# A four-layer latent network on eight cores: bf16 maxima, unread matmuls joined, and a rearranged first cross-attention

### Which function is being tuned?

```python
x = x + _L0_xattn_ref(ctx_768, _layernorm(x), mask, ...)   # keys from the context and from the latents, q and k normalised
x = x + _L0_attn_ref(_layernorm(x), ...)
x = x + _L0_ffn_ref(_layernorm(x), ...)
x = x + _L1_xattn_ref(_layernorm(x), ctx_768, Wq, Wk, Wv, Wo, bo)   # 16 heads of 64, softmax over the context
x = x + _L1_attn_ref(_layernorm(x), w_q, w_k, w_v, w_o)             # 16 heads of 64
x = x + _L1_ffn_ref(_layernorm(x), Wg, Wu, Wd)                      # 8 experts, all used
x = x + _L2_xattn_ref(_layernorm(x), ctx_768, ...)
x = x + _L2_attn_ref(_layernorm(x), ...)                            # 16 heads of 8
x = x + _L2_ffn_ref(_layernorm(x), weight)                          # ternary weights, quantised rows
x = x + _L3_xattn_ref(_layernorm(x), ctx_768, ...)                  # top 32 scores, FiLM, S4D convolution, an MLP
x = x + _L3_attn_ref(_layernorm(x), ...)
x = x + _L3_ffn_ref(_layernorm(x), ...)                             # 8 experts, top 2
```

### Which lines change?

Five things change. `fill` is called in more places of layers 3, 4, 6, 7, 8, 9, 10 and 11, counted from 0 (133 more matmuls of 512 bf16 columns). The maxima of the cross-attentions are kept in bf16 and turned by matmuls with a bf16 identity. In the first cross-attention the latents fill their key chunk twice, which drops the zeroing of that buffer and the matmul that masks the padding; the floors of the key sums lie beside the sums, so that one reduction takes both; the low half of the own context is made after the first key fold; loads and some steps of the start are reordered; the two small maximum matmuls sit between groups of key matmuls; the last batch's shift and exponential run in two halves. The products of the S4D kernel are spread as 1, 3 and 4 over layers 5, 6 and 9 in place of 5 and 3 over layers 5 and 9.

```diff
@@ layer_l0_cross
-    mxp, mq = late.take(P)[0:KP], late.take(1)
+    mxp, mq = late.take(P, BF16)[0:KP], late.take(1, BF16)
-        load_T(e, 0)
+        e.wait_ge(setup["x_in"].sem, setup["x_in"](16))
+        load_T(e, 0)
+        e.wait_ge(rows_in[0].sem, 16)
+        load_rows(e, 1)
         e.dma_start(g.w["l0x"][:, first:], g.a["l0x"][:, first:]).then_inc(f["l0_w_late"].sem, 16)
-        load_rows(e, 1)
         load_rows(e, 2)
...
-        p.memset(latT, 0.0).then_inc(f["l0_lat_zero"].sem, 1)
-        e.wait_ge(f["l0_lat_zero"].sem, f["l0_lat_zero"](1))
...
+        def own_low():
             p.tensor_tensor(g.cT_lo, ctxT[0][0:DC, :], g.cT_hi[0:DC, :], ALU.subtract).then_inc(f["l0_own"].sem, 1)
             e.wait_ge(f["l0_own"].sem, f["l0_own"](1))
 
         own_context()
         key_fold(0)
+        own_low()
         scaled(0)
...
-            ln(v.tensor_reduce(ksum, ksq[b % 2].rearrange("p c (h d) -> p c h d", h=2)[:, :, :, 0:32], AX.X, ALU.add))
-            v.tensor_tensor(ksum, ksum, floor[b % 3][:, :, None].to_broadcast([KP, NCH + 1, 2]), ALU.max).then_inc(f["k_sum"].sem, 1)
+            ln(v.tensor_reduce(sf[b % 3][:, :, :, 0], ksq[b % 2].rearrange("p c (h d) -> p c h d", h=2)[:, :, :, 0:32], AX.X, ALU.add))
+            v.tensor_reduce(ksum, sf[b % 3], AX.X, ALU.max).then_inc(f["k_sum"].sem, 1)
...
-        v.tensor_tensor(t, t, mrow[:, None, :].to_broadcast([KP, NCH + 1, P]), ALU.subtract).then_inc(f["s_last"].sem, 1)
+        for part in LAST:
+            n = part.stop - part.start
+            v.tensor_tensor(t[:, part, :], t[:, part, :], mrow[:, None, :].to_broadcast([KP, n, P]), ALU.subtract).then_inc(f["s_last"].sem, 1)
...
+        a.activation(latT[:, :, S:], latT[:, :, 0:S], ACT.Copy).then_inc(f["l0_lat2"].sem, 1)
...
-                    t.matmul(o, latT[:, b, :], wlat[:, b, :], start=True, stop=False)
-                    m = t.matmul(o, padrow, g.ones[0:1, :], start=False, stop=True)
+                    m = t.matmul(o, latT[:, b, :], wlat[:, b, :], start=True, stop=True)
...
-            t.transpose(misc[:, 0:KP], mxp, g.ident[0:KP, 0:KP]).then_inc(f["s_maxT"].sem, 1)
+            t.matmul(misc[:, 0:KP], mxp, g.ident_bf[0:KP, 0:KP], start=True, stop=True).then_inc(f["s_maxT"].sem, 1)
...
-            max_T(b)
             if b + 2 < B:
-                keys(b + 2)
-            if b == B - 2:
-                values(0)
-            max_bcast(b)
+                keys(b + 2, {1: lambda: max_T(b), 3: lambda: max_bcast(b)})
+            else:
+                max_T(b)
+                if b == B - 2:
+                    values(0)
+                max_bcast(b)
@@ cross_attention
-                i = t.matmul(MT[:, P * u:P * u + P], m[b % 2][:, u:u + 1], g.ident, start=True, stop=True)
+                i = t.matmul(MT[:, P * u:P * u + P], m[b % 2][:, u:u + 1], g.ident_bf, start=True, stop=True)
...
+        fill(g, 2, 1)
         values(NBLK - 1)
+        fill(g, 4, 1)
         output(NBLK - 1)
+        fill(g, 9, 1)
@@ layer_l1_self
         ln1["pe"](e)
+        fill(g, 1, 1)
...
+        fill(g, 6, 2)
         pe_T(e, f["b_P0"], 0)
+        fill(g, 4, 2)
         pe_T(e, f["b_P1"], 1)
+        fill(g, 2, 2)
...
-        fill(g, 1, 0)
+        fill(g, 2, 0)
...
-        fill(g, 4, 0)
+        fill(g, 9, 0)
@@ narrow_self
         ln1["pe"](e)
+        fill(g, 1, 6)
...
+        fill(g, 2, 6)
         e.wait_ge(f["n_kT"].sem, f["n_kT"](1))
...
+        fill(g, 8, 6)
         if soft:
...
         pe_T(e, f["n_P1"], 1)
+        fill(g, 2, 5)
...
         i.then_inc(f["n_o"].sem, 1)
+        fill(g, 3, 5)
         e.wait_ge(f["n_rows"].sem, f["n_rows"](1))
         t.transpose(g.ps[:, 2, 0:S], orow, g.ident[0:S, 0:S]).then_inc(f["n_oT"].sem, 1)
+        fill(g, 1, 5)
...
         t.matmul(g.ps[0:S, 3, 0:D], oT, woT, start=True, stop=True).then_inc(f["n_y"].sem, 1)
+        fill(g, 15 if soft else 9, 5)
@@ layer_l2_quant
+        fill(g, 1, 5)
...
+        fill(g, 10, 5)
@@ layer_l3_cross
+        fill(g, 1, 6)
...
+        fill(g, 1, 6)
...
+        fill(g, 4, 6)
...
-        fill(g, 6, 0)
+        fill(g, 14, 0)
@@ pool of layers 5, 6 and 9
-        g.s4["pool_products"](e, range(0, 5))
+        g.s4["pool_products"](e, range(0, 1))
...
+        if layer == 6:
+            e.wait_ge(ln1["ready"].sem, ln1["ready"](1))
+            g.s4["pool_products"](e, range(1, 4))
...
-        g.s4["pool_products"](e, range(5, 8))
+        g.s4["pool_products"](e, range(4, 8))
@@ layer_l3_moe
         ln1["pe"](e)
+        fill(g, 1, 3)
```

More of the change, by code:

```diff
@@ L347, in layer_l0_cross @@
     stats, mv = late.take(6 * NCH)[0:KP], late.take(2 * NCH)[0:KP]
-    floor = [late.take(NCH + 1)[0:KP] for _ in range(3)]
+    sf = [late.take(4 * (NCH + 1)).rearrange("p (c h two) -> p c h two", h=2, two=2)[0:KP] for _ in range(3)]
     lnfloor = late.take(1)
@@ L358, in layer_l0_cross @@
     zsel, zlat = late.take(S), late.take(CW)
-    padrow = late.take(KP)[0:1]
     maskf = tmp.take(KEYS)[0:B]
@@ L368, in layer_l0_cross @@
     first_norm = layernorm(g, g.x, lat, nt=NT, out_T=latT[:, :, 0:S], gain=g.col("l0x_gl"), shift=g.col("l0x_bl"), bank=4, again=True, between=lambda e: (row_stats(e, 0), row_variances(e, 0)))
-    f = flags(g, l0_own=1, l0_zero=1, l0_pool_w=1, l0_w_late=16, l0_lat_zero=1, l0_mask=1, l0_bo=1,
+    f = flags(g, l0_own=1, l0_zero=1, l0_pool_w=1, l0_w_late=16, l0_mask=1, l0_bo=1,
               c_var=B, c_std=B, c_stdT=B, c_stdT_sb=B, c_scaled=B, k_mm=NKS * B, k_sq=NKS * B, k_fold=B, k_sum=B, k_inv=B,
-              s_mm=NGS * B, s_ready=NGS * B, s_max=B, s_maxT=B, s_mq=B, s_mb=B, s_mrow=B, s_shift=B - 1, s_last=1, s_p=B, o_mm=B, o_sb=B)
+              s_mm=NGS * B, s_ready=NGS * B, s_max=B, s_maxT=B, s_mq=B, s_mb=B, s_mrow=B, s_shift=B - 1, s_last=2, s_p=B + 1, o_mm=B, o_sb=B)
     f = steps(g, f, rows_T="l0_wT l0_latT", products="q_mm q_ss l0_F l0_F_lat l0_o0 l0_o1 l0_o2 l0_y1 l0_y2", dve_step="q_max q_ready l0_F_dve l0_norm0 l0_norm1 l0_norm2",
-              act_step="l0_wmean l0_wcentred l0_w_act q_sq l0_latr q_inv l0_F_act")
+              act_step="l0_wmean l0_wcentred l0_w_act q_sq l0_latr l0_lat2 q_inv l0_F_act")
     f.update(flags(g, x_done=1))
@@ L382, in layer_l0_cross @@
     PARTS = ((0, 4, 0, 1), (4, 6, 0, 1), (6, B, 3, 5))
+    LAST = (slice(0, 7), slice(7, NCH + 1))
     def row_stats(e, b):
@@ L454, in pool @@
         ln, p = g.link["pool"], nc.gpsimd
-        p.memset(latT, 0.0).then_inc(f["l0_lat_zero"].sem, 1)
-        e.wait_ge(f["l0_lat_zero"].sem, f["l0_lat_zero"](1))
-        ln = g.link["pool"]
         ln(p.memset(avT, 0.0))
@@ L463, in pool @@
         ln(p.memset(wall[DC:DC + 2, :, :], 1.0))
-        ln(p.memset(padrow, MASKED))
         for i in range(3):
-            ln(p.memset(floor[i][:, LAT:LAT + 1], 64.0e-16))
+            ln(p.memset(sf[i][:, LAT, :, 1], 64.0e-16))
         ln(p.memset(lnfloor, LN_FLOOR))
-        p.memset(padrow[:, 0:S], 0.0).then_inc(f["l0_zero"].sem, 1)
+        p.tensor_copy(g.ident_bf, g.ident).then_inc(f["l0_zero"].sem, 1)
         e.wait_ge(f["l0_zero"].sem, f["l0_zero"](1))
@@ L526, in pool @@
             shift(b)
-        e.wait_ge(f["s_last"].sem, f["s_last"](1))
+        e.wait_ge(f["s_last"].sem, f["s_last"](2))
         g.ffn_prep["pool"](e)
@@ L554, in dve @@
         e.wait_ge(f["l0_zero"].sem, f["l0_zero"](1))
-        variances(1)
+        row_stats(e, 1)
         e.wait_ge(f["q_ss"].sem, f["q_ss"](1))
         v.tensor_scalar(qinv, g.ps[:, 3, :], 64.0e-16, None, ALU.max).then_inc(f["q_max"].sem, 1)
-        row_stats(e, 2)
+        row_variances(e, 1)
         e.wait_ge(f["q_inv"].sem, f["q_inv"](1))
         v.scalar_tensor_tensor(out=qn, in0=g.ps[:, 2, :], scalar=qfac, in1=qinv, op0=ALU.mult, op1=ALU.mult).then_inc(f["q_ready"].sem, 1)
-        row_variances(e, 2)
+        variances(2)
         e.wait_ge(f["l0_F"].sem, f["l0_F"](1))
@@ L567, in dve @@
         i.then_inc(f["l0_F_dve"].sem, 1)
-        row_stats(e, 3)
         key_sums(0)
-        row_variances(e, 3)
         def scores(b, j):
@@ L599, in dve @@
             key_max(b)
+            if b == 0:
+                variances(3)
             if b + 1 < B:
@@ L662, in deviations @@
             ln(a.activation(lnv, mv.rearrange("p (c two) -> p c two", two=2)[:, :, 1], ACT.Ln, bias=g.eps5[0:KP, :]))
-            a.activation(floor[b % 3][:, 0:NCH], lnv, ACT.Exp, bias=lnfloor[0:KP, :])
+            a.activation(sf[b % 3][:, 0:NCH, :, 1], lnv[:, :, None].to_broadcast([KP, NCH, 2]), ACT.Exp, bias=lnfloor[0:KP, :])
             a.activation(std, lnv, ACT.Exp, scale=0.5)
@@ L697, in probs @@
         def probs(b):
-            done = (f["s_shift"].sem, f["s_shift"](b + 1)) if b < B - 1 else (f["s_last"].sem, f["s_last"](1))
-            e.wait_ge(*done)
-            a.activation(s[b % 3], s[b % 3], ACT.Exp).then_inc(f["s_p"].sem, 1)
+            if b < B - 1:
+                e.wait_ge(f["s_shift"].sem, f["s_shift"](b + 1))
```

(35 more changed lines are left out.)

### Where does the old version spend its time?

How to read it: one execution, slowest core, us unless ns; L and a number is a source line. 1 busy time by engine, 2 the same in 40 slices (tenths; PEclk the granted TensorE clock), 3 DMA queues, 4 the chain that set the end, 5 groups by cost and what they waited for, 6 DMA issues and landing times.

```text
span 455.0 us, 7493 instructions; the slowest of 8 cores (451.4 to 455.0 us)
## 1 busy us (share of the span) xinstructions
PE 378.9 (83%) x2800; PEld 276.6 (61%) x2813; DVE 291.2 (64%) x733; ACT 193.3 (42%) x397; POOL 222.3 (49%) x247
## 2 busy tenths in 40 slices
PE   2798999999899879999969798999965436898567
PEld 1467899997744534688847565688853213674334
DVE  2988998888869776655334225655345489936353
ACT  3544455542249561565621433565633241113521
POOL 6955978785760040243449899443412169201000
PEclk9999999999999999999975899999995567999659
DMA  7649885000000005987000000000012000550000
GB/s 177 195 115 253 209 240 158 1 3 1 0 1 0 2 0 179 336 295 243 1 0 1 1 1 1 0 1 1 1 39 113 0 0 0 177 195 0 0 2 3
DMA packets 5797, 33.57 MB, mean 74 GB/s; under 512 B 1233, under 2 KB 2050, under 8 KB 4994
## 3 DMA queue, kind: packets, MB, share of 16 engines
q1 hardware_dynamic: 4992, 32.97, 23.7%
q10 hardware_dynamic: 770, 0.13, 0.2%
HBM read 32.96 MB, written 0.03 MB: 73 GB/s over the span
## 4 chain that ended last, share of the span: by engine, by line
PE 50%; DVE 28%; ACT 8%; issue 5%; POOL 4%; DMA 3%; ACTq 1%; DVEq 0%; POOLq 0%
DVE room L2593 3%; PE banks L864 3%; DVE room L2588 3%; PE banks L799 3%; PE banks L1610 3%; PE banks L1626 2%; PE banks L1630 2%; PE banks L1627 2%; PE banks L1611 2%; PE banks L1612 2%; DMA room<-in_mask_tok 2%; PE banks L1589 2%; PE banks L1894 2%; PE banks L838 2%; PE banks L244 2%
## 5 line engine op out<-in xcount | busy, mean ns | idle before, releaser
L244 PE MATMUL banks<-ctx_hi 128*128 128x512 bf16 x264 | 67.0, 386 | 11.7 <-DVE room L2593 10.2
L1428 POOL TENSOR_TENSOR room<-room 128x768 bf16<-128x768 f32 (+1 forms) x24 | 40.6, 1693 | 70.1 <-ACT room L1467 41.8
L244 PEld LDWEIGHTS banks<-ctx_hi 128*128 128x128 bf16 x277 | 27.2, 104 | 37.7 <-issue 12.3
L1490 DVE TENSOR_REDUCE room<-banks 128x1 f32<-128x512 f32 x64 | 34.8, 584 | 22.6 <-PE banks L1589 22.1
L1466 ACT ACTIVATE room<-banks 128x768 bf16<-128x768 f32 (+1 forms) x32 | 27.7, 864 | 27.9 <-PE banks L1612 26.5
L505 POOL TENSOR_TENSOR room<-room 128x1792 f32<-128x1792 f32 x7 | 23.5, 3357 | 14.1 <-ACT room L695 14.1
L1610 PE MATMUL banks<-room,ctxT_hi 97*128 97x256 bf16 x104 | 28.5, 274 | 0.0
L1611 PE MATMUL banks<-room,ctxT_hi 96*128 96x256 bf16 x104 | 28.4, 273 | 0.0
L1612 PE MATMUL banks<-room,ctxT_lo 96*128 96x256 bf16 x104 | 28.1, 270 | 0.0
L1467 ACT ACTIVATE room<-banks 128x768 f32<-128x768 f32 (+1 forms) x32 | 27.5, 860 | 0.0
L588 DVE TENSOR_REDUCE room<-room 128x128 f32<-128x1792 f32 x8 | 26.7, 3332 | 0.3
(11 more groups left out here) (582 smaller groups left out, 937.2 us busy)
## 6 DMA issues: line engine op xcount, KB each, us to landing
room<-in_moe SPq DMA_DIRECT2D x1, 6144.0 KB, 30.1
room<-in_ctx_rows SPq DMA_DIRECT2D x9, 637.0 KB, 7.1
room<-in_ctx_T SPq DMA_DIRECT2D x8, 624.0 KB, 5.9
room<-in_moe SPq DMA_DIRECT2D x1, 4100.0 KB, 15.1
room<-in_l1s SPq DMA_DIRECT2D x1, 2048.0 KB, 9.4
room<-in_l1x SPq DMA_DIRECT2D x1, 1920.0 KB, 11.8
room<-in_l2x SPq DMA_DIRECT2D x1, 1920.0 KB, 34.8
room<-in_moe_b SPq DMA_DIRECT2D x1, 1024.0 KB, 7.9
```

The source lines that it names most:

```text
L244: g.nc.tensor.matmul(g.ps[:, bank, :], rows[:, 0:P], rows[:, 0:BANK], start=True, stop=True)
L1428: eng.tensor_tensor(pl[k % 3][:, 0:n, :], pf[k % 2][:, 0:n, :], ph[k % 3][:, 0:n, :], ALU.subtract).then_inc(sem, 1)
L1490: v.tensor_reduce(pm[:, u // 4, u % 4:u % 4 + 1], unit_bank(b, u)[:, 0:n], AX.X, ALU.max).then_inc(f["x_red"].sem, 1)
```

### What were the times without the change?

| | before |
|---|---|
| time, median of 2 runs | 459.61 us (457.25 to 461.98) |
| the profiled execution's own time | 456.81 us |
| its span, slowest of the 8 cores | 455.0 us (451.4 to 455.0) |
| PE busy | 378.9 us (83%) |
| PEld busy | 276.6 us (61%) |
| DVE busy | 291.2 us (64%) |
| ACT busy | 193.3 us (42%) |
| POOL busy | 222.3 us (49%) |
| chain that ended last | PE 50%, DVE 28%, ACT 8%, issue 5%, POOL 4%, DMA 3% |

### What was predicted before the run?

It took half-clock TensorE/VectorE chains after 230 us and PE and DVE in the first cross-attention's steady state as bounds. Savings of 16 + 2.5 + 3 + 0.8 + 2 - 3, about 21 us, from 458 gave 437 us (429 to 447).

### Faster or slower?

The kernel now needs 1.1% more time.

| | before | after |
|---|---|---|
| time, median | 457.5 us (10 runs) | 464.24 us (11 runs) |
| ratio after/before | | 1.0114, 95% interval 1.0073 to 1.0155 |
| profiled execution: its own time | 456.81 us | 465.05 us |
| its spans, all 8 cores | 451.4 to 455.0 us | 451.2 to 463.3 us |
| granted TensorE clock, mean of a core | 0.916 to 0.921 | 0.937 to 0.962 |

The account below looks back on a forecast made before the run.

Parts of the forecast that it names:

- lose about 0.4 us in each of 8 batches: First cross-attention: bf16 transposes of the maxima and no padding matmul save PE and DVE this much per batch, 3 us.
- 2 to 3 us at the start: First cross-attention: the low half, 3.14 us on the chain, moves behind the first key fold; 2.5 in the sum.
- 0.8 at the end: First cross-attention: running the last batch in halves gives 0.8 us.
- the 6.3 us forecast: First cross-attention: the sum's terms of 2.5, 3 and 0.8 us taken together.
- The added unread matmuls keep the clock up: Stages after 230 us: matmuls filling TensorE's gaps hold full clock; 16 us over layers 4, 7, 9, 10 and 11.
- less 3 us for those that stand in the way: Deduction of 3 us from the sum for added matmuls that stand in the way of real ones.
- the head of layer 9: Start of layer 9: an estimated 3 us of the 16 us from the added unread matmuls.
- Two us for bf16 maxima in the later cross-attentions: Two later cross-attentions: keeping the maxima in bf16 gives 2 us together.
- The strongest way to the other side: Clock stays at half despite additions; bunches outlast gaps by 1 to 2 us in some eight places; about 462 us.

### Why was the prediction wrong?

The forecast was 437 us (429 to 447) by holding the clock up in layers 4 to 11, by shortening the first cross-attention and by bf16 maxima. The kernel took 464.2 us (463.3 over the runs that the ratio counts), where before took 457.5. **The main cause: two places where small VectorE operations were moved, in relative time, beside a long GpSimd operation that started within 0.1 us of them. They were held until it ended; TensorE idled behind them, was then granted half clock, and in one of the two places played its queue out late.** With the S4D split put back and the denominator moved one batch ahead, and all else of the change kept, the kernel took 446.9 us: 16.4 us less.

- *Left out: the new split of the S4D products (1, 3, 4 over layers 5, 6 and 9 in place of 5, 0, 3).* The forecast's sum has no term for it and gives no reason for that. With four products in layer 9, the cross-attention with the search for the largest scores, the GpSimd addition of 128x2048 starts together with a 128x64 VectorE operation, which took 4.57 us in place of 0.24. TensorE then idled 5.03 us and was granted 0.50 of its clock for the next 17.1 to 20.5 us, and its unread matmuls outlasted the wait by 6.5 us. The new split alone in the kernel before took layer 9 from 65.7 to 77.1 us; the old split put back in the changed kernel gave 9.1 us. This is the step that failed, by omission.
- *In the first cross-attention TensorE and VectorE "lose about 0.4 us in each of 8 batches", plus 2 to 3 us at the start and 0.8 at the end.* The direction held up to batch 5: 3.5 us ahead on the fastest core. What failed was to add up engine times as if nothing depended on which engine comes first. The shift of the scores on GpSimd now started 0.06 us ahead of a small tensor_tensor of the S4D denominator; that one took 3.8 us more than before and the next one 1.9 us more, and then 26 score matmuls took 5.7 in place of 3.2 us. With the denominator one batch earlier, layers 0 and 1 took 151.7 in place of 160.3 us. Of the 6.3 us forecast, 2.3 were there at the median core.
- *The clock of the first cross-attention has no term in the forecast either.* Before, no core was at half clock in layers 0 and 1. With the S4D split put back and the denominator earlier, two cores without half clock took 148.4 and 148.6 us there where before took 153.1 to 155.2, most of the 6.3 us forecast; but five of the eight had 3.4 to 17.1 us of it, and the slowest took 157.8 us. The slowest core of before had taken 154.4. So the slowest core lost 3.4 us where 6.3 were forecast as a gain, and this makes up most of what separates 446.9 us from 437. That the half clock is the cause of this loss is read from the cores side by side and was not tried. Part of it starts with waits for the rows of a batch; what starts the rest stays open. With the first loads in their old order the kernel took 445.4 us in place of 446.9, no clear difference.
- *The added unread matmuls keep the clock up: 16 us, less 3 us for those that stand in the way.* The mechanism was right. The granted clock rose from 0.50 to 1.00 in layers 4 and 7, and the projections of layer 4 fell from 7.09 to 3.79 us (forecast 3.6), the first 16 matmuls of the experts in layer 11 from 3.3 to 3.7 us down to 1.95 (1.8). The size was off: 13 us were forecast in all, and without the added matmuls the kernel took 9.2 us more. Layer 4 gained 3.8 us at the median core where 6 were forecast. The forecast had read the one core that was at half clock at the output too: there the output took 3.44 us, on the seven others 1.98 already, which is what it took after the change. Layer 7 gained 2.4 us (forecast 3), the head of layer 9 at most 1.8 (3), layers 10 and 11 2.1 (4).
- *Two us for bf16 maxima in the later cross-attentions.* Right: 2.4 us in the kernel without the added unread matmuls, 2.8 with them.
- *The strongest way to the other side* was named as the clock staying at half while the added matmuls run, with 462 us. It was by luck that this lies close to the measured time. The clock did fall to half, but for another reason, and in layer 9 it was unread matmuls of the kernel before that stood in the way.

The Trainium skill, on the page "SBUF — State Buffer", section "Who interferes with whom", says that VectorE and GpSimd have one pair of SBUF ports in common, held by whoever issues first for the whole instruction; a tensor_scalar can take it, and a tensor_tensor does when both its inputs are in SBUF. The traces here agree in what is held: a TENSOR_SCALAR (0.24 to 4.57 us) and a TENSOR_TENSOR (0.21 to 4.02 us) were, while the scores' TENSOR_TENSOR with one input in PSUM took 2.08 to 2.24 us for two (2.09 before), and the TENSOR_REDUCE of the key maximum 3.21 to 3.38 us (3.28 to 3.37). The order is less sharp: on two of the eight cores the shift also started first, by 0.05 and 0.07 us, and it was the second of the small tensor_tensor after it that was held.

### What carries over to other kernels?

List, wherever work moves on GpSimd or VectorE, each long GpSimd operation and each small VectorE operation with all operands in SBUF that start within a few microseconds of each other, and ask which comes first after the change: an engine that is off the chain of waits can still hold one that is on it. Put the small ones into a stretch in which GpSimd has only short work. Unread matmuls that bridge an idle time of TensorE are worth their place, but in a queue that is played in order they also turn a late start into a later one: check them against the case that the clock is at half. And read a row of a long stretch on more than one core before it goes into a sum: one of those used here stood on one core of eight.

### What was not expected of the hardware?

- An operation of 128x64 elements can cost 4.6 us of VectorE and 11 us of a layer (65.7 to 77.1 us), with a lead of GpSimd of 0.01 to 0.05 us.
- The floors' maximum took 0.19 to 1.13 us as a tensor_tensor (before) and 0.21 to 0.22 us in every batch as a tensor_reduce (after), with GpSimd's work beside it in both.
- The GpSimd shift, 128x1792 f32 in both kernels, took 3.35 to 3.36 us in all 56 cases of before, and 3.98 to 4.12 us in all 56 of after. With the new split alone in the kernel before it kept its 3.35 to 3.36. Its operands lie at other addresses after the change; whether that is the reason was not tried.
- Before, the eight cores ended layers 0 and 1 within 2.1 us of each other; after, within 10.5 us. The slowest core sets the time, so a gain at the median core of 13.5 us (453.4 to 439.9, with the split put back and the denominator earlier) came out as 10.6 (457.5 to 446.9).
